# Routed experts: results weighted per slot at eviction, summed plainly, constant products moved

## The chip, the cores and the metric

The kernel is one program on one NeuronCore of a Trainium2 chip. The metric is device time in microseconds of one execution. Engines are named as the profile names them: PE (TensorE), its weight loads PEld, DVE (VectorE), ACT (ScalarE), POOL (GpSimd) and SP, which here only issues DMAs. PSUM has eight banks of 128 partitions by 512 float32.

## What is computed

A Perceiver of four layers on 1024 tokens (16 sequences of 64) of width 128, with 16 contexts of 128 tokens. Each layer is a cross attention, a self attention and a feed-forward part, all residual. The change touches the feed-forward parts of layers 0 and 1, mixtures of eight experts with two experts per token and a fixed capacity. Layer 0, cut to what matters:

```python
topv, topi = top_k(softmax(xt @ wg), 2);  topv = topv / sum(topv)
gate = topv * (pos < capacity)                     # capacity 256, pos: place in the expert's list
h = relu(disp @ w1 + b1);  y = h @ w2 + b2         # disp: [8, 256, 128], the rows sent to each expert
out = sum(gate[..., None] * y[topi, pos], axis=1)
```

Layer 1 has capacity 320 (the heaviest tokens are kept), two input products, `(x @ pre) * silu(x @ gate)`, then one output product, no biases, and weights normalised again after the capacity cut. Its result is again the sum over a token's two experts of weight times expert result.

## The kernel before, in words

Every engine has its own hand-written instruction stream; semaphores alone set the order between engines, and within one engine the order of the code is the order of work. Tokens lie as eight tiles of 128 rows in `x`. There is one routine per engine for routed experts, shared by both layers through a record `r`: `r0` (layer 0, 16 blocks of 128 slots, two per expert) and `r1` (layer 1, 20 blocks, five for two experts, the middle one shared; `r.pairs` and `r.gated` are true).

*The slot list.* `dve_slots` works out, for each of the 2 x 1024 (token, choice) pairs, the slot that it goes to, and builds one-hot matrices of its lane (`lane_hot`, L976) and its block (`block_hot`, L979 and L981), in two halves. `pe_lists` (L870) multiplies them, 8 small products per half, into PSUM bank 5; DVE turns that into `row_id`, the row number of each slot (L984 to L992), and signals POOL.

*The gates.* Right after that, DVE picks each token's two weights (L994, L997) into `gcol`.

*The experts.* POOL's `pool_routed` gathers the slots' rows from HBM with one indirect DMA per block (L841), four experts ahead, and then alternates: gather for expert e+4, scatter of expert e's results into `made` in HBM (L851). PE's `pe_routed` transposes an expert's rows (`turn`, L882), multiplies them with the first weights in four chunks of the hidden width (L308, the helper line of all such products), and one expert later with the second weights (`y`, L308). ACT copies the turned rows (L928) and applies the nonlinearity (L943 in layer 0; L938 in layer 1, where DVE then multiplies the two halves, L1021). DVE copies the results from PSUM (`rows_out`, L1009; L1012 for the part of the shared block) and signals the scatter. In layer 1 `rows_out` of an expert stands between the third and fourth hidden product of the next.

*The end.* When all scatters of a queue have landed, SP loads `made` back in eight pieces (L820). Meanwhile PE and DVE do the keys and values of the next cross attention. Then DVE adds `gcol` times row to `x`, tile by tile (L1036), 16 operations of 128 columns with a drain after every second one (L1038), and signals `x_done`. Behind it stand the norm of the next stage and PE's constant products.

*Constant products.* `pe_idle_work` (L280) issues products of constants into an unused bank; nobody reads them. Eight stand ahead of the first `turn` in `pe_routed`. In layer 0, PE first computes the expert biases times the gates (`pe_f0`: transpose of the gates L1048, ACT's copy L1061, eight products against `l0f_b2`) into banks 0 and 1 and waits (`f0_b`, 5) until DVE has added them to `x` (L1087); only then `pe_routed` begins, because the experts' first products use the same banks.

## Time and profile before

| | |
|---|---|
| median of three runs | 1007.87 us (1006.98 to 1008.04) |
| profiled execution, own time | 1004.5 us |
| its span, first to last instruction | 1002.3 us |
| mean granted TensorE clock | 0.910 |
| PE busy | 809.3 us (81%) |
| DVE busy | 646.0 us (64%) |
| ACT busy | 324.0 us (32%) |
| POOL busy | 259.9 us (26%) |

The span is what all rows count from: a time such as 101.43 is microseconds after the first instruction. Busy shares are averages over some forty stages with different limits, so each stage is read by itself.
### The profile page before, as it was taken

To read this page: it belongs to the slowest core of one execution; us is meant where nothing else is said; L and a number is where in the kernel's file an instruction comes from. 1 tells how busy PE (TensorE), PEld (TensorE's weight loads), DVE (VectorE), ACT (ScalarE), POOL (GpSimd) and SP (SyncE) were. 2 spreads that over 40 slices of the span, in tenths; PEclk is the share of its full clock that TensorE was granted. 3 is DMA by queue.
4 is the path that set the end of the run, shared out by engine and by line. 5 is a ranking of instruction groups with operands and counts; after the bars stand their busy time and mean duration, and the time that the engine had idled before them with its cause. 6 is when DMAs were issued, how large, how long until landed. Compare 5 with 4: busy or idle time off the path is not lost.

```text
span 1002.3 us, 18150 instructions
## 1 busy us (share of the span) xinstructions
PE 809.3 (81%) x6648; PEld 516.7 (52%) x6648; DVE 646.0 (64%) x1773; ACT 324.0 (32%) x748; POOL 259.9 (26%) x349
## 2 busy tenths in 40 slices
PE   5873967569585615996888899999998989987997
PEld 3442852244263502774465566666664665635664
DVE  4775047976678474334698777777776668884444
ACT  3100527926216101221333222222226953420211
POOL 1012635730170004432164000000005744510000
PEclk9995998978888756998999999999998999997999
DMA  9421420000000401312001011111101000001110
GB/s 362 179 100 40 132 66 1 2 2 1 0 2 1 168 0 29 127 59 61 1 2 34 16 40 32 38 39 39 39 9 32 4 3 2 3 1 32 32 40 21
DMA packets 26217, 44.87 MB, mean 45 GB/s; under 512 B 3616, under 2 KB 20896, under 8 KB 25120
## 3 DMA queue, kind: packets, MB, share of 16 engines
q1 hardware_dynamic: 23840, 39.16, 11.6%
q0 software_dynamic: 2304, 4.72, 1.6%
q8 instruction: 47, 0.77, 0.3%
q14 instruction: 26, 0.21, 0.1%
HBM read 34.43 MB, written 9.44 MB: 44 GB/s over the span
## 4 chain that ended last, share of the span: by engine, by line
PE 60%; DVE 20%; DVEq 6%; POOL 5%; issue 4%; ACT 4%; DMA 1%; ACTq 0%; SPq 0%; POOLq 0%
PE ps L308 54%; DVE big L1650 2%; DVEq L1647 2%; POOL work L1209 2%; PE ps L1370 2%; DVE stats L256 1%; PE ps L292 1%; POOL rstd L274 1%; DVEq L1657 1%; POOL big L1196 1%; DVE e L2044 1%; PE ps L280 1%; DVE moments L259 1%; DVE work L1488 1%; DVE et L1899 1%
## 5 line engine op out<-in xcount | busy, mean ns | idle before, releaser
L308 PE MATMUL ps<-xnt,slots 128*128 128x512 f32 x424 | 200.8, 598 | 2.0 <-DVE k L2274 1.9
L308 PEld LDWEIGHTS ps<-slots,big 128*128 128x128 f32 (+1 forms) x1168 | 150.6, 191 | 57.1 <-issue 40.2
L308 PE MATMUL ps<-slots,big 128*128 128x128 f32 (+1 forms) x1168 | 154.4, 279 | 7.2 <-DVE big L2168 4.1
L274 POOL TENSOR_TENSOR rstd<-variance,minus_half 128x4 f32<-128x4 f32 x30 | 30.7, 1023 | 374.1 <-DVE variance L261 374.1
L308 PEld LDWEIGHTS ps<-xnt,slots 128*128 128x128 f32 x424 | 73.3, 192 | 58.7 <-issue 56.1
L1979 ACT ACTIVATE work<-ps 128x512 f32<-128x512 f32 x72 | 43.0, 597 | 146.6 <-PE ps L308 146.5
L280 PE MATMUL ps<-cbs 128*128 128x512 bf16 (+1 forms) x251 | 67.4, 395 | 27.7 <-DVEq L1038 12.8
L1065 DVE SCALAR_TENSOR_TENSOR x<-ps,gcol,x 128x128 f32<-128x128 f32 x288 | 81.1, 344 | 6.6
L2168 DVE TENSOR_TENSOR big<-work,ps 128x512 f32<-128x512 f32 x72 | 49.5, 687 | 45.7 <-ACT work L1979 45.4
L308 PE MATMUL ps<-big,work 64*128 64x128 f32 (+2 forms) x320 | 56.8, 452 | 16.3 <-POOL work L1712 4.8
L280 PEld LDWEIGHTS ps<-cbs 128*128 128x128 bf16 x251 | 25.9, 111 | 60.8 <-DVE variance L261 16.0
L308 PE MATMUL ps<-work,slots 128*128 128x320 f32 (+1 forms) x192 | 55.5, 432 | 1.7 <-ACT work L928 1.2
L841 POOL DMA_INDIRECT v<-rows,row_id x32 | 30.8, 964 | 79.4 <-DVE row_id L992 70.2
L308 PE MATMUL ps<-xnt,wsb 128*128 128x512 f32 x100 | 47.1, 619 | 2.1 <-ACT xnt L303 1.1
L303 ACT COPY xnt<-ps 128x512 f32<-128x512 f32 x22 | 12.6, 586 | 109.5 <-PE ps L292 109.5
L1021 DVE TENSOR_TENSOR big<-work,ps 128x320 f32<-128x320 f32 x32 | 15.6, 487 | 50.0 <-ACT work L938 49.7
L2257 ACT ACTIVATE work<-ps 128x512 f32<-128x512 f32 x34 | 20.3, 597 | 79.9 <-PE ps L308 79.9
L851 POOL DMA_INDIRECT made<-e,row_id x36 | 35.2, 977 | 40.6 <-DVE e L1012 29.1
L308 PEld LDWEIGHTS ps<-work,slots 128*128 128x128 f32 x192 | 35.2, 196 | 15.8 <-issue 7.1
L308 PE MATMUL ps<-et,work 128*32 128x64 f32 x1536 | 37.7, 230 | 6.8 <-POOL work L1209 5.7
L308 PEld LDWEIGHTS ps<-big,work 64*128 64x128 f32 x320 | 26.1, 206 | 28.0 <-issue 16.2
L2358 DVE TENSOR_TENSOR work<-work,ps 128x512 f32<-128x512 f32 x26 | 17.9, 688 | 34.7 <-ACT work L2257 34.7
(332 smaller groups left out, 1455.8 us busy)
## 6 DMA issues: line engine op xcount, KB each, us to landing
slots<-in_l2f SPq DMA_DIRECT2D x36, 192.0 KB, 2.4
slots<-in_l1f SPq DMA_DIRECT2D x8, 768.0 KB, 4.5
slots<-in_l0f SPq DMA_DIRECT2D x8, 514.0 KB, 3.7
slots<-in_l3f SPq DMA_DIRECT2D x17, 192.0 KB, 2.4
made<-slots SPq DMA_DIRECT2D x2, 1024.0 KB, 16.2
rows<-xn SPq DMA_DIRECT2D x4, 512.0 KB, 6.0
et<-made SPq DMA_DIRECT2D x16, 128.0 KB, 2.5
rows<-slots SPq DMA_DIRECT2D x1, 1280.0 KB, 15.8
```

Source lines behind the costliest of these rows:

```text
L274: pool.tensor_tensor(rstd[:, 4 * h:4 * h + 4], variance[:, 4 * h:4 * h + 4], minus_half[:, 4 * h:4 * h + 4], ALU.pow).then_inc(rstd_ready, 1)
L280: pe.matmul(bank(7)[:, 0:width], cstb("identb"), cstb("causal")[:, 0:width], start=True, stop=True)
L308: return pe.matmul(o, lhs, rhs, start=start, stop=stop)
L841: pool.indirect_dma_start(slot_rows(b), None, r.rows, bass.IndirectOffsetOnAxis(ap=row_id[:, b:b + 1], axis=0)).then_inc(rt_back[e % 4], 16)
L851: pool.indirect_dma_start(r.made, bass.IndirectOffsetOnAxis(ap=row_id[:, b:b + 1], axis=0), data, None).then_inc(rt_made[s], 16)
L1065: return dve.scalar_tensor_tensor(x[:, t, :], src, gate, x[:, t, :], ALU.mult, ALU.add)
L1209: pool.tensor_tensor(l1_values[:, s, :].rearrange("p (j h d) -> p j h d", j=4, d=HD), v[:, b, :].rearrange("p (h d) -> p h d", d=HD).unsqu ...
L1370: last = pe.transpose(bank(4 + i // 4)[:, i % 4 * 128:i % 4 * 128 + 128], exps[:, s, 128 * i:128 * i + 128], cst("ident"))
L1647: dve.drain()
L1979: act.activation(silus[:, s % 2, :], bank(2 * (s % 2)), ACT.Silu).then_inc(f.silu, 1)
L2168: dve.tensor_tensor(h_at(s % 2, 0), silus[:, s % 2, :], bank(2 * (s % 2) + 1), ALU.mult).then_inc(f2.h, 1)
L2257: act.activation(silus[:, s % 2, :], bank(2 * (s % 2)), ACT.Silu).then_inc(f3.silu, 1)
```

## The change

The weight of a result is applied where the result leaves PSUM, slot by slot, and the final sum is then a plain addition. For that DVE makes the two weights of each token into three bfloat16 parts (so that their sum is the float32 value), spreads them over the block one-hots (`gate_hot`), and PE multiplies those with the lane one-hots (`pe_slot_gates`, 16 products of 3 x blocks columns into bank 5), after the second product of expert 0; DVE sums the three parts into `slot_gate`. In layer 0 the bias products go to banks 4 and 5, where results land later, so the wait for their addition moves from ahead of `pe_routed` to ahead of `pe_slot_gates`. The constant products are placed anew: 8 ahead of the lists, 4 between their halves, 4 behind; ahead of the first `turn` 14 in layer 1 and none in layer 0 (8 in both before). `row_id` is written directly by the last arithmetic step, without a cast behind it. `lane_hot` moves to another tile, since it must outlive the first expert.

```diff
@@ -274,10 +274,10 @@
                 pool.tensor_tensor(rstd[:, 4 * h:4 * h + 4], variance[:, 4 * h:4 * h + 4], minus_half[:, 4 * h:4 * h + 4],
                                    ALU.pow).then_inc(rstd_ready, 1)
 
-        def pe_idle_work(pe, count, width=512):
+        def pe_idle_work(pe, count, width=512, at=7):
 
             for _ in range(count):
-                pe.matmul(bank(7)[:, 0:width], cstb("identb"), cstb("causal")[:, 0:width], start=True, stop=True)
+                pe.matmul(bank(at)[:, 0:width], cstb("identb"), cstb("causal")[:, 0:width], start=True, stop=True)
 
         def pe_turn(pe, m, src, norm=None, pauses=None):
             if norm is not None:
@@ -772,12 +772,15 @@
         hots = sb("hots", [128, 2 * T, 20])
         kept = sb("kept", [128, 2 * T])
         row_id = sb("row_id", [128, 20], U32)
+        slot_gate = sb("slot_gate", [128, 20])
+        gate_part = sb("gate_part", [128, 3, 2 * T], BF16)
         slot_i = sb("slot_i", [128, 2 * T], I32)
         lane_i = sb("lane_i", [128, 2 * T], I32)
         block_i = sb("block_i", [128, 2 * T], I32)
         slot_cols = work[:, 1024:1024 + r1.slots]
-        lane_hot = big[:, 0:1024].bitcast(BF16).rearrange("p (c m) -> p c m", m=128)
-        block_hot = big[:, 1024:1344].bitcast(BF16).rearrange("p (c g) -> p c g", c=2 * T)
+        lane_hot = et[:, 1024:2048].bitcast(BF16).rearrange("p (c m) -> p c m", m=128)
+        gate_hot = big[:, 3328:3840].bitcast(BF16).rearrange("p (c g) -> p c g", c=2 * T)
+        block_hot = big[:, 1280:1600].bitcast(BF16).rearrange("p (c g) -> p c g", c=2 * T)
 
         def slot_rows(n):
 
@@ -864,11 +867,23 @@
 
         def pe_lists(pe, r):
 
+            pe_idle_work(pe, 8, at=0)
             for h in range(2):
-                pe.wait_ge(rt_hot, 2 * r.n + h + 1)
+                pe.wait_ge(rt_hot, 3 * r.n + h + 1)
                 for c in range(T * h, T * h + T):
                     last = pe.matmul(bank(5)[:, 0:2 * r.blocks], lane_hot[:, c, :], block_hot[:, c, 0:2 * r.blocks],
                                      start=(c == 0), stop=(c == 2 * T - 1))
+                if h == 0:
+                    pe_idle_work(pe, 4, at=0)
+            last.then_inc(rt_list, 1)
+            pe_idle_work(pe, 4, at=0)
+
+        def pe_slot_gates(pe, r):
+
+            pe.wait_ge(rt_hot, 3 * r.n + 3)
+            for c in range(2 * T):
+                last = pe.matmul(bank(5)[:, 0:3 * r.blocks], lane_hot[:, c, :], gate_hot[:, c, 0:3 * r.blocks],
+                                 start=(c == 0), stop=(c == 2 * T - 1))
             last.then_inc(rt_list, 1)
 
         def pe_routed(pe, r):
@@ -885,6 +900,8 @@
             def y(e):
                 s = e % 4
                 pe.wait_ge(rt_h, 32 * n + 4 * (e + 1))
+                if e == 1:
+                    pe.wait_ge(rt_rows, 8 * n + 1)
                 waitfrom(pe, rt_rows, 8 * n, e - 1)
                 for i, (at0, m, p) in enumerate(r.parts(e)):
                     for c in range(4):
@@ -893,7 +910,8 @@
                                   slots[:, s, a:a + 128], start=(c == 0), stop=(c == 3))
                 last.then_inc(rt_y, 1)
 
-            pe_idle_work(pe, 8)
+            if r.gated:
+                pe_idle_work(pe, 14, at=0)
             turn(0)
             for e in range(8):
                 s = e % 4
@@ -913,6 +931,10 @@
                     if c == 1:
                         if e:
                             y(e - 1)
+                        else:
+                            if n == 0:
+                                pe.wait_ge(f0_b, 5)
+                            pe_slot_gates(pe, r)
                         if e < 7:
                             turn(e + 1)
             y(7)
@@ -980,21 +1002,45 @@
                                   cst("column")[:, c].unsqueeze(2).to_broadcast([128, T, r.blocks]), ALU.mult)
                 dve.tensor_scalar(block_hot[:, c, r.blocks:2 * r.blocks], at, cst("one_on"), None, ALU.mult).then_inc(rt_hot, 1)
             row, spare = lg[:, 0, 0:r.blocks], lg[:, 1, 0:r.blocks]
-            dve.wait_ge(rt_list, r.n + 1)
+            dve.wait_ge(rt_list, 2 * r.n + 1)
             dve.tensor_copy(spare, bank(5)[:, r.blocks:2 * r.blocks])
             dve.drain()
             dve.scalar_tensor_tensor(row, bank(5)[:, 0:r.blocks], 128.0, spare, ALU.mult, ALU.add)
             dve.drain()
             dve.scalar_tensor_tensor(spare, row, 0.0, cst("slot_mark")[:, 0:r.blocks], ALU.is_equal, ALU.mult)
             dve.drain()
-            dve.scalar_tensor_tensor(spare, row, -1.0, spare, ALU.add, ALU.add)
-            dve.drain()
-            dve.tensor_copy(row_id[:, 0:r.blocks], spare).then_inc(rt_slots, 1)
+            dve.scalar_tensor_tensor(row_id[:, 0:r.blocks], row, -1.0, spare, ALU.add, ALU.add).then_inc(rt_slots, 1)
+
+        def dve_slot_gates(dve, r, pick):
+
             for j in range(2):
                 dve.tensor_tensor(tmp[:, :, 16 + 8 * j:24 + 8 * j], pick[j], gates[:, :, 0:8], ALU.mult)
             dve.drain()
+            rest = gcol[:, 0, :]
             for j in range(2):
-                dve.tensor_reduce(gcol[:, j, 0:T], tmp[:, :, 16 + 8 * j:24 + 8 * j], AX.X, ALU.add)
+                dve.tensor_reduce(rest[:, T * j:T * j + T], tmp[:, :, 16 + 8 * j:24 + 8 * j], AX.X, ALU.add)
+            dve.drain()
+            for i in range(3):
+                dve.tensor_copy(gate_part[:, i, :], rest)
+                dve.drain()
+                last = dve.tensor_tensor(gate_hot[:, :, r.blocks * i:r.blocks * i + r.blocks], hots[:, :, 0:r.blocks],
+                                         gate_part[:, i, :].unsqueeze(2).to_broadcast([128, 2 * T, r.blocks]), ALU.mult)
+                if i < 2:
+                    dve.tensor_tensor(rest, rest, gate_part[:, i, :], ALU.subtract)
+                    dve.drain()
+            last.then_inc(rt_hot, 1)
+
+        def dve_slot_gates_summed(dve, r):
+
+            g = r.blocks
+            dve.wait_ge(rt_list, 2 * r.n + 2)
+            parts = bank(5)[:, 0:3 * g]
+            dve.tensor_copy(slot_gate[:, 0:g], parts[:, 0:g])
+            dve.drain()
+            dve.tensor_tensor(slot_gate[:, 0:g], slot_gate[:, 0:g], parts[:, g:2 * g], ALU.add)
+            dve.drain()
+            dve.tensor_tensor(slot_gate[:, 0:g], slot_gate[:, 0:g], parts[:, 2 * g:3 * g], ALU.add)
+            dve.drain()
 
         def dve_routed(dve, r):
             n = r.n
@@ -1006,10 +1052,14 @@
                     dve.wait_ge(rt_made[s], stored(r, s, 1))
                     if r.pairs and s % 2 == 0:
                         dve.wait_ge(rt_made[s + 1], stored(r, s + 1, 1))
-                last = dve.tensor_copy(result(s)[:, 0:256], bank(4 + s % 2)[:, 0:256])
+                for i, b in enumerate(r.own_blocks(e)):
+                    last = dve.tensor_scalar(result(s)[:, 128 * i:128 * i + 128], bank(4 + s % 2)[:, 128 * i:128 * i + 128],
+                                             slot_gate[:, b:b + 1], None, ALU.mult)
                 if r.pairs:
                     at0, m, p = r.parts(e)[2]
-                    last = dve.tensor_copy(result(s - s % 2)[p:p + m, 256:384], bank(4 + s % 2)[p:p + m, 256:384])
+                    b = r.shared_block(e)
+                    last = dve.tensor_scalar(result(s - s % 2)[p:p + m, 256:384], bank(4 + s % 2)[p:p + m, 256:384],
+                                             slot_gate[p:p + m, b:b + 1], None, ALU.mult)
                 last.then_inc(rt_rows, 1)
 
             for e in range(8):
@@ -1028,14 +1078,15 @@
                 rows_out(7)
             dve_values(dve, n + 1)
             dve.drain()
-            for g in range(4):
-                dve.wait_ge(rt_got[g], 32 * (n + 1))
-                for j in range(2):
-                    for t in (2 * g, 2 * g + 1):
-                        c = T * j + t
-                        last = dve.scalar_tensor_tensor(x[:, t, :], et[:, 128 * c:128 * c + 128], gcol[:, j, t:t + 1],
-                                                        x[:, t, :], ALU.mult, ALU.add)
-                    dve.drain()
+            for j in range(2):
+                for h in range(2):
+                    if j == 0:
+                        for g in (2 * h, 2 * h + 1):
+                            dve.wait_ge(rt_got[g], 32 * (n + 1))
+                    a = N * j + 512 * h
+                    dve.tensor_tensor(x[:, 4 * h:4 * h + 4, :], x[:, 4 * h:4 * h + 4, :],
+                                      et[:, a:a + 512].rearrange("p (t d) -> p t d", d=D), ALU.add)
+                dve.drain()
             dve.nop().then_inc(x_done, 1)
 
         def pe_f0(pe, stage, m):
@@ -1048,10 +1099,9 @@
             pe.transpose(bank(7)[0:64, 0:128], xi[:, 0, 0:64], cst("ident")).then_inc(f0_b, 1)
             pe.wait_ge(f0_b, 3)
             for t in range(T):
-                last = mm(pe, bank(t // 4)[:, t % 4 * 128:t % 4 * 128 + 128], et[0:64, 0:128],
+                last = mm(pe, bank(4 + t // 4)[:, t % 4 * 128:t % 4 * 128 + 128], et[0:64, 0:128],
                           w("l0f_b2", 128 * t, 128)[0:64, :])
             last.then_inc(f0_b, 1)
-            pe.wait_ge(f0_b, 5)
             pe_routed(pe, r0)
 
         def act_f0(act, m):
@@ -1083,9 +1133,11 @@
             dve_gates(dve, 8, 2)
             dve_slots(dve, r0, [picks[:, j, :, 0:8] for j in range(2)], [place[:, T * j:T * j + T, :] for j in range(2)])
             dve.tensor_copy(xi[:, 0, 0:64].rearrange("p (t e) -> p t e", e=8), gates[:, :, 0:8]).then_inc(f0_b, 1)
+            dve_slot_gates(dve, r0, [picks[:, j, :, 0:8] for j in range(2)])
             dve.wait_ge(f0_b, 4)
-            dve.tensor_tensor(x[:, :, :], x[:, :, :], banks(0, 2, 128), ALU.add).then_inc(f0_b, 1)
-            dve.drain()
+            dve.tensor_tensor(x[:, :, :], x[:, :, :], banks(4, 2, 128), ALU.add).then_inc(f0_b, 1)
+            dve.drain()
+            dve_slot_gates_summed(dve, r0)
             dve_routed(dve, r0)
 
 
@@ -2113,6 +2165,8 @@
             dve_picks(dve, 8, 2, 1.1920929e-07)
             dve_gates(dve, 8, 2)
             dve_capacity(dve)
+            dve_slot_gates(dve, r1, [picks[:, j, :, 8:16] for j in range(2)])
+            dve_slot_gates_summed(dve, r1)
             dve_routed(dve, r1)
 
 
```

## Rows read from the trace of the kernel before

**Rows 1.** The view of the cores: span and mean granted clock.
```profile
core 0: 1002.3 us, clock 0.910
```

**Rows 2.** Chain of waits, layer 0, experts begin: start us, us, what.
```profile
91.22 0.17 DVE row_id L992
...
93.00 3.79 PE ps L308 x16
...
98.10 3.33 PE ps L280 x8
...
101.43 0.23 PE ps L882 x2
```

**Rows 3.** Timeline, layer 0: start us, us, engine, line, operation.
```profile
87.89 0.40 PE L870 MATMUL ps<-big 128*128 128x32 bf16 x8 [5.45 <-DVE big L981]
...
89.79 0.40 PE L870 MATMUL ps<-big 128*128 128x32 bf16 x8 [1.50 <-DVE big L981]
...
93.81 0.95 POOL L841 DMA_INDIRECT v<-rows,row_id  x1 [0.30 <-issue]
...
103.80 0.94 POOL L841 DMA_INDIRECT v<-rows,row_id  x1 [0.30 <-issue]
...
107.80 1.00 POOL L851 DMA_INDIRECT made<-e,row_id  x1 [3.06 <-DVE e L1009]
...
132.19 0.97 POOL L851 DMA_INDIRECT made<-e,row_id  x1 [0.30 <-issue]
...
133.67 0.96 POOL L851 DMA_INDIRECT made<-e,row_id  x1 [0.52 <-DVE e L1009]
...
137.26 3.96 SPq L820 DMA_DIRECT2D et<-made  x8
...
141.56 5.57 DVE L1036 SCALAR_TENSOR_TENSOR x<-et,gcol,x 128x128 f32<-128x128 f32 x16
```

**Rows 4.** Who waited for whom, 90 to 147: us in total, times, longest us.
```profile
POOL made L851 <- DVE e L1009: 3.6, 2, 3.1
```

**Rows 5.** Windows, loads end: us, busy per engine, PEclk, DMA share, GB/s.
```profile
143.00:143.10 0.10, 0.00 (x0) 0.00 (x0) 0.10 (x1) 0.00 (x0) 0.00 (x0) 1.00 0.08 21
...
470.80:470.90 0.10, 0.00 (x0) 0.00 (x0) 0.07 (x1) 0.00 (x0) 0.00 (x0) 0.50 0.01 0
```

**Rows 6.** The chain of waits, layer 1, start of the experts.
```profile
389.10 2.51 DMA v<-rows,row_id
...
393.22 4.61 PE ps L308 x8
...
398.19 2.15 PE ps L308 x8
```

**Rows 7.** The timeline of layer 1's experts and combine.
```profile
416.28 0.29 DVE L1012 COPY e<-ps 64x128 f32<-64x128 f32 x1
...
416.61 0.49 DVE L1021 TENSOR_TENSOR big<-work,ps 128x320 f32<-128x320 f32 x1
...
468.08 5.43 DVE L1036 SCALAR_TENSOR_TENSOR x<-et,gcol,x 128x128 f32<-128x128 f32 x16
```

**Rows 8.** Windows for TensorE's granted clock (the column PEclk).
```profile
97.60:101.00 3.40, 2.90 (x7) 1.03 (x8) 0.45 (x1) 0.00 (x0) 2.79 (x3) 0.50 0.22 58
...
394.60:398.00 3.40, 3.40 (x9) 2.12 (x8) 0.49 (x1) 0.57 (x2) 2.48 (x4) 0.50 0.19 49
...
386.00:388.00 2.00, 1.88 (x5) 0.42 (x3) 0.35 (x2) 0.00 (x0) 1.21 (x2) 0.56 0.00 0
```

**Rows 9.** Who waited for whom, 385 to 475.
```profile
PEld ps L308 <- DVE big L1021: 3.1, 8, 1.6
```

**Rows 10.** Groups of VectorE by shape: busy us, mean ns of one, idle before.
```profile
L1909 DVE TENSOR_TENSOR x<-x,xi 128x1024 f32<-128x1024 f32 x1 | 1.2, 1226 | 0.1
...
L981 DVE TENSOR_SCALAR big<-hots,cfs 128x128 bf16<-128x128 f32 x2 | 0.6, 281 | 0.0
...
L266 DVE TENSOR_SCALAR xn<-x,moments,rstd 128x128 f32<-128x128 f32 x88 | 24.5, 341 | 1.4
```

## The prediction

> **What bounds the kernel now.** I began with the cores view: one core, span 1002.3 us [rows 1]. The profiled execution took 1004.5 us, so 2.2 us lie around the span. It is 3.4 us below the 1007.87 us median of the three runs shown; I work out differences in the profiled execution and take them from the median. The change touches two short stretches, the routed experts of layer 0 (about 91 to 147 us) and of layer 1 (about 384 to 474 us), so shares of the whole page say little; I read the chain of waits of each, then the timeline.
>
> Layer 0, start: the chain [rows 2] runs from the slot list (row_id, 91.22) over a copy of the gates, the bias products (3.79 us on PE), the addition to x and eight constant products (3.33) and only then, at 101.43, to the turn of the first expert's rows. The second gather was issued at 93.81 [rows 3], and an issue lands 2.51 us later [rows 6], at 96.3. So PE, not the gathers, holds this start, by 5 us. Layer 0, middle: one expert takes PE 3.73 us, while POOL needs four indirect DMAs per expert, two gathers and two scatters, at about 1.28 us each. POOL's scatters waited for VectorE only twice [rows 4]: the first (107.80) and the last pair (133.67); a scatter at 132.19, 0.97 long, plus the usual 0.30 between two, leaves POOL free at 133.46 [rows 3]. POOL's queue is almost the bound. Layer 0, end: the results come back in eight loads issued from 137.26 on over 3.96 us, and their last packets end just after 143.0 [rows 3, 5]. The combine, 16 operations with a drain after every second, takes from 141.56 to 147.13 [rows 3] and hides the loads.
>
> Layer 1, start: the third gather is issued at 389.10 and lands 2.51 us later; that wait ends last [rows 6], while the eight constant products before it are long over. They bring the clock back within 386 to 388 (0.56, the column PEclk) but don't keep it: it is 0.50, its lower level of 1.2 GHz, in 394.6 to 398.0 [rows 8], and the first eight expert records take 4.61 us where the next eight take 2.15 [rows 6]. Middle: PE waits eight times for VectorE's hidden product [rows 9]. End: combine from 468.08 to 473.51, last packets at 470.8 to 470.9 [rows 5, 7].
>
> **Layer 0, the start.** The cast into row_id goes: one step of 0.17 and the drain behind it, 0.25 us. Against it, four constant products now stand between the two halves of pe_lists; at half clock one takes 3.33/8 = 0.42, four 1.67. The first half runs at 87.89 for 0.40, so they end at 89.96, and the second half, ready at 89.79 [rows 3], is some 0.15 late. Net the list is 0.1 earlier and the gathers land at 96.2. The eight constant products ahead of the first half fall where PE idles (from the prefix sums, 82.5, to 87.9): 3.4 us in 5.4, no cost. PE then: list done 90.35, four constant products to 92.0, then transpose and copy of the gates (0.8) and the bias products (3.79) to 96.6. That passes the gathers' 96.2, so the first turn is at 96.6, 4.8 us earlier than 101.43. The addition to x waits on nothing new and ends at 97.9, before the second product of expert 0. VectorE's gate work (the products and sums that stood there before, then three rounds of copy, broadcast product and subtraction, about 0.83 a round by steps of 0.25 to 0.33) ends near 94.7, under the bias products: hidden; without that cover it would cost its 2.5. Added on PE's path are sixteen list-like products for the slot gates, twice the 0.40 of rows 3, 0.8 us. So PE is 4.0 us earlier if the clock follows. Before, the clock was at half through 101.0 [rows 8] after PE had been mostly busy from 93 on; now PE is busy nearly without gap from 87.9, so I take it as back by the first turn. If it stays at half until 101, some 4.2 us of work take twice as long as they should: 4.0 becomes 1.9. Both ends are kept.
>
> **Layer 0, the rest.** rows_out(0) ends about 103.6, but POOL has gathers to issue until 103.80 + 0.94 − 0.1, so its first scatter starts at 104.94 instead of 107.80: 2.86 us, not 4. From there its queue is full; the last pair starts at 132.19 − 2.86 + 0.97 + 0.30 = 130.6 against 133.67, 3.1 us earlier, and rows_out(7) is ready by 129.5. The loads start at 134.2 and land at 140.1. **The combine** becomes four additions of 512 columns with two drains. The 1024-column addition lasts 1.226 [rows 10], so I take 0.6 for each that another follows and 0.7 for the last. The first runs while loads fly. The second needs the last pair of loads, so the end is landing + 0.05 + 0.6 + 0.1 (drain) + 0.6 + 0.7 = 142.2, where it was 147.2. Layer 0 gives 5.0 us. The arithmetic alone would have given 5.6 − 2.6 = 3.0 behind the 3.1; 1.1 of it is lost to landings. The weighted eviction, two operations in place of one, is hidden behind POOL here.
>
> **Layer 1.** The list is again 0.1 earlier. Constant products: four behind the lists and fourteen more. At half clock eighteen take 7.5 us, from 384.4 to 391.9; but with only eight of them the clock was back inside 386 to 388 [rows 8], and at full clock one takes half, so they end near 390 and leave PE idle 1.5 us instead of 3.8 before the rows land at 391.5. I take full clock for the first turn. Then: turn 0.55, copy and gap 0.65, the first eight records 2.15 instead of 4.61, to 394.9; slot gates 0.4; VectorE sums the three parts in three steps, 0.75, and only then multiplies the first hidden block (0.49), for which the third product waits: it starts at 396.6, not 398.19 [rows 6], 1.6 earlier. The sum on VectorE costs over 1 us on the path, the clock gives 2.7. If the clock is still half, about 1 us is lost instead. **Weighted eviction**: a 256-wide copy and a 64-row one become three operations; a one-scalar TENSOR_SCALAR of 128 columns lasts 0.28, the two-scalar one 0.34 [rows 10]. Started 0.20 apart, the three cost 0.07 more than the two copies; end to end at 0.34 each, 0.3 more. They stand just ahead of a hidden product (copy 416.28 + 0.29, product 416.61 [rows 7]) for which PE waits [rows 9]. I take 0.07, the nearer row being the one-scalar form, over seven experts 0.45; the far end is 2.2. It is not below nothing, since operations are only added. The expert loop then ends 1.15 earlier. **Combine**: last landing 470.95 − 1.15 = 469.8, plus 2.05, is 471.85 where it was 473.55: 1.7 us. One rule speaks against the change: the Trainium skill, VectorE: DVE Perf Modes, section Rules for kernel authors, says that a flush follows each operation whatever one chains, so their count is what to minimise. By it the added operation would cost 0.15 per expert rather than 0.07, and layer 1 would give 1.1.
>
> y(1) now waits for the first eviction; before, it began a microsecond after that eviction anyway. Queued behind it are the next expert's products, which need that microsecond no sooner: no cost. SP's loads of weights move with PE. Sum: 5.0 + 1.7 = 6.7 us; profiled 997.8, median 1007.9 − 6.7 = **1001.2 us**.
>
> **Rivals.** *A, the clock returns late* in one or both stretches. For: it is at half at both starts now [rows 8]. Against: denser PE work ahead of each. Price: layer 0 gives 5.0 − (3.1 − 1.9) = 3.8, layer 1 nothing: 1004.1. *B, the combine's whole gain shows*, the loads not ending last: 3.1 + 3.0 and 1.15 + 2.8 = 10.0, 997.9. Against it stand the last packets of rows 5. *C, the gathers are held up* in layer 0 by the new VectorE operations beside them (2.5 us between 91.4 and 94.7); before, VectorE idled there, so no row speaks for or against. If all of it adds: 6.7 − 2.5 = 4.2, 1003.7. The Trainium skill, SBUF — State Buffer, section SBUF: two separate sides, describes such an exclusive port pair of VectorE and GpSimd; no row here shows it. *D, slower:* the weighted eviction makes VectorE the bound of layer 1. If one such operation from PSUM with a scalar column took 0.6 us, an eviction would take 1.8 instead of 0.61; with 0.03 of slack that is 1.16 × 7 = 8.1 us in place of 0.45, so 1007.9 − 7.15 + 8.1 = 1008.9. It decides from about 0.55 us an operation on; the 128-column rows are at 0.28 and 0.34 [rows 10].
>
> **How the numbers follow.** Forecast 0.60, A 0.19, B 0.09, C 0.06, D 0.04, and 0.02 for gains that vanish in the stages behind. A measurement tells 0.2%, 2.0 us, from no change, so faster is below 1005.9. Forecast, B and C are faster, A in 0.16 of its 0.19: faster 0.91, same 0.05, slower 0.04. The range goes from B, 997.9, to A with half the far end of the eviction, 1005.0; D is outside.
>
> **What would show it.** First turn of layer 0 near 96.6, first scatter near 104.9, POOL then without waits until the last pair at 130.6; in the combine a wait on loads before the second addition and an end 2 us after the last packet. Layer 1: clock 1.00 at the first expert, third product at about 396.6, the hidden product behind the evictions 0.07 later than now. The prediction is wrong if POOL still waits often, if the clock is 0.50 at the first turns, or if an eviction operation takes over 0.4 us.

## The result and the profile after

The changed kernel takes 1005.45 us in the median of 20 runs (1000.01 to 1008.33), the kernel before 1008.25 in 20 runs on the same chips (1002.36 to 1011.21). The two medians lie 2.8 us apart; the ratio estimated from all runs is 0.9967, with an interval of 0.9953 to 0.9981, which is 3.3 us faster, between 1.9 and 4.7. The sign came as forecast, the size did not: 6.7 us were forecast. The profiled execution took 1001.27 us, its span is 999.5 where it was 1002.3 [rows 1].

The page of the changed kernel, its first lines (busy time, share of the span, instructions):

```profile
span 999.5 us, 18282 instructions
...
PE 815.8 (82%) x6695; PEld 517.9 (52%) x6710; DVE 649.6 (65%) x1785; ACT 324.6 (32%) x748; POOL 260.7 (26%) x349
```

**Layer 0.** The timeline of the changed kernel (start us, us, engine, line, operation, idle time before it and what ended that):

```profile
91.84 2.05 PE L308 MATMUL ps<-wsb,et 64*128 64x128 f32 x16 [0.35 <-ACT et L1111]
...
95.99 0.44 PE L897 MATMUL ps<-cfs,v 128*128 128x128 f32 x2 [2.10 <-DMA v<-rows,row_id]
...
99.22 2.85 PE L308 MATMUL ps<-work,slots 128*128 128x256 f32 x8
...
103.44 0.95 POOL L844 DMA_INDIRECT v<-rows,row_id  x1 [0.30 <-issue]
...
104.78 1.00 POOL L854 DMA_INDIRECT made<-e,row_id  x1 [0.39 <-DVE e L1056]
...
130.65 0.97 POOL L854 DMA_INDIRECT made<-e,row_id  x1 [0.45 <-DVE e L1056]
...
134.25 3.96 SPq L823 DMA_DIRECT2D et<-made  x8
...
138.59 0.69 DVE L1087 TENSOR_TENSOR x<-x,et 128x512 f32<-128x512 f32 x1 [0.16 <-issue]
140.70 2.06 DVE L1087 TENSOR_TENSOR x<-x,et 128x512 f32<-128x512 f32 x3 [1.42 <-DMA et<-made]
...
142.88 0.87 DVE L256 BATCH_NORM_STATS2 stats<-x 128x6 f32<-128x128 f32 x4
```

The first turn (L897) stands at 95.99 and waits for its gather; before, it stood at 101.43 behind PE's own work [rows 2]. The first scatter (L854) starts 0.39 us after POOL's last early gather has ended, at 104.78 instead of 107.80 [rows 3], where two of POOL's operations otherwise stand 0.30 apart: POOL's queue is now the floor, the earliest time that this scatter can have. Its distance to the last pair, 25.87 us, is what it was. The loads are issued at 134.25 (137.26 before), and the combine, four additions of 512 columns, ends at 142.76 (147.13 before).

Who waited for whom in layer 0 of the changed kernel, 90 to 147 (us in total, times, longest):

```profile
DVE x L1087 <- DMA et<-made: 1.4, 1, 1.4
...
POOL made L854 <- DVE e L1056: 0.8, 2, 0.4
```

POOL's waits for VectorE fell from 3.6 us [rows 4] to 0.8, and the combine has a wait that it did not have. Windows of the changed kernel (us, busy per engine, PEclk, DMA share, GB/s):

```profile
90.90:97.70 6.80, 3.80 (x24) 2.85 (x23) 4.10 (x15) 0.64 (x3) 4.60 (x5) 1.00 0.12 33
97.70:101.20 3.50, 3.50 (x25) 2.86 (x24) 0.52 (x3) 1.81 (x5) 2.59 (x4) 0.51 0.15 48
140.20:140.30 0.10, 0.00 (x0) 0.00 (x0) 0.00 (x0) 0.00 (x0) 0.00 (x0) 1.00 0.06 15
...
385.00:391.00 6.00, 4.19 (x31) 2.94 (x32) 1.42 (x5) 3.01 (x5) 4.62 (x5) 1.00 0.18 55
464.60:464.70 0.10, 0.00 (x0) 0.00 (x0) 0.00 (x0) 0.00 (x0) 0.00 (x0) 0.50 0.02 5
```

The clock is up for the bias products (2.05 us instead of 3.79 [rows 2]), falls to half at 97.7 and comes back at 101.2, so eight expert records take 2.85 us (the next expert's eight, from 103.91 on, take 1.89). The last packets move at 140.2 to 140.3 and at 464.6 to 464.7.

**Layer 1.** The timeline of the changed kernel:

```profile
385.07 0.55 PE L897 MATMUL ps<-cfs,v 128*128 128x128 f32 x3 [1.59 <-DMA v<-rows,row_id]
...
386.28 2.39 PE L308 MATMUL ps<-work,slots 128*128 128x320 f32 x8 [0.66 <-ACT work L950]
...
388.51 0.60 PE L885 MATMUL ps<-big,et 128*128 128x60 bf16 x16
...
389.15 0.18 DVE L1038 COPY slot_gate<-ps 128x20 f32<-128x20 f32 x1 [6.73 <-PE ps L885]
...
389.90 0.89 DVE L1071 TENSOR_TENSOR big<-work,ps 128x320 f32<-128x320 f32 x2
...
390.45 4.88 PE L308 MATMUL ps<-work,slots 128*128 128x320 f32 x16 [1.08 <-DVE big L1071]
...
400.59 0.60 DVE L1056 TENSOR_SCALAR e<-ps,slot_gate 128x128 f32<-128x128 f32 x2
...
408.40 0.60 DVE L1056 TENSOR_SCALAR e<-ps,slot_gate 128x128 f32<-128x128 f32 x2
...
409.02 0.36 DVE L1061 TENSOR_SCALAR e<-ps,slot_gate 64x128 f32<-64x128 f32 x1
409.40 0.49 DVE L1071 TENSOR_TENSOR big<-work,ps 128x320 f32<-128x320 f32 x1
...
452.63 0.61 DVE L1056 TENSOR_SCALAR e<-ps,slot_gate 128x128 f32<-128x128 f32 x2 [3.16 <-PE ps L308]
...
458.77 3.96 SPq L823 DMA_DIRECT2D et<-made  x8
...
463.07 0.69 DVE L1087 TENSOR_TENSOR x<-x,et 128x512 f32<-128x512 f32 x1 [1.40 <-DMA et<-made]
465.04 2.06 DVE L1087 TENSOR_TENSOR x<-x,et 128x512 f32<-128x512 f32 x3 [1.27 <-DMA et<-made]
```

The first eight records take 2.39 us, not 4.61 [rows 6]. Then the slot gates are summed (389.15 to 389.90), and only then comes the first hidden product, for which the third product on PE (390.45) waits. From 408.40 on, an eviction is followed by the hidden product a full 1.00 us after it began. Who waited for whom, layer 1 of the changed kernel, 380 to 472:

```profile
PEld ps L308 <- DVE big L1071: 5.5, 9, 1.6
```

It was 3.1 us in 8 waits [rows 9]. The trace thus shows both a gain and new waits behind it.

**How the stages are compared.** The stretches that the change does not touch vary from one execution to the next. Over the 14 profiled executions of this study the stretch from about 216 to 302 us took 83.3 to 87.8 us (in the shortest of them PE was busy for 62.1 us of it, in the longest for 66.9, while VectorE's 63 us stayed; in the changed kernel, with 83.4 us, the granted clock was 0.94 there, in e1, with 87.8 us, 0.86), that from 477 to 549 took 71.9 to 76.8, that from 550 to 753 took 203.4 to 207.3. Each of these ranges is larger than the effects sought. I therefore measure each layer's stage by itself: from the first instruction of its slot list (before: 83.65 and 377.83; after: 83.45 and 371.44) to the first norm statistics behind its combine. All numbers of this table are starts in us after that first instruction, taken from the timelines. The first turn is there the start of PE's product; a chain of waits counts it only from the end of the product before, which is why before has 101.27 here (17.62) and 101.43 in rows 2.

| kernel | L0: first turn | first scatter | loads | end | L1: first turn | first scatter | loads | end |
|---|---|---|---|---|---|---|---|---|
| before | 17.62 | 24.15 | 53.61 | 63.59 | 13.83 | 31.12 | 87.23 | 95.79 |
| after | 12.54 | 21.33 | 50.80 | 59.43 | 13.63 | 30.29 | 87.33 | 95.77 |
| b1_before_again | 17.85 | 26.91 | 56.36 | 66.33 | 13.71 | 31.08 | 87.18 | 95.74 |
| b2_before_again | 17.84 | 24.62 | 54.07 | 64.05 | 13.74 | 31.06 | 87.16 | 95.77 |
| e1_plain_eviction | 12.53 | 22.15 | 51.62 | 60.12 | 13.81 | 30.22 | 86.34 | 94.51 |
| e2_products_as_before | 15.55 | 22.94 | 52.39 | 60.85 | 13.79 | 33.11 | 90.13 | 98.41 |
| e3_combine_by_landing | 12.60 | 21.45 | 50.90 | 59.23 | 13.78 | 30.43 | 87.47 | 94.57 |
| e4_sum_late | 12.50 | 22.95 | 52.41 | 61.04 | 13.71 | 29.02 | 86.06 | 94.49 |
| e5_broadcast_eviction | 12.54 | 21.22 | 50.58 | 59.07 | 13.61 | 30.08 | 86.37 | 94.73 |
| e7_bias_banks_alone | 13.07 | 21.45 | 50.90 | 60.88 | 13.89 | 31.24 | 88.96 | 97.52 |
| e8_six_products | 15.08 | 24.28 | 53.73 | 62.29 | 13.74 | 30.40 | 87.42 | 95.80 |
| e9_four_mends | 15.05 | 22.27 | 51.73 | 60.06 | 13.66 | 28.78 | 85.07 | 92.20 |
| e10_bare_lists | 12.45 | 22.33 | 51.79 | 60.28 | 13.65 | 30.30 | 87.32 | 95.68 |
| e6_three_mends | 12.42 | 21.22 | 50.48 | 58.80 | 13.77 | 28.90 | 85.21 | 92.59 |

Before against after, profile against profile: layer 0 gives 63.59 − 59.43 = 4.2 us, layer 1 gives 0.0. The forecast had 5.0 and 1.7. So the theory for the experiments was: layer 0 works as predicted; in layer 1 the clock's gain at the start is real and three costs consume it, the sum of the gates, the three-part eviction and a combine that waits for the last landing anyway. Its rival: layer 1's stage gains nothing because the clock's gain never came, or because something behind (POOL, landings) holds it.

### The profile page after: what moved, and what is told of

It reads as the page before. It is cut to its first block, busy times and chain, and to the rows that moved or that the text cites. A ratio compares the mean times of both kernels' runs of the same rounds, so it can differ in the third digit from the quotient of the medians.

```text
span 999.5 us, 18282 instructions
## 1 busy us (share of the span) xinstructions
PE 815.8 (82%) x6695; PEld 517.9 (52%) x6710; DVE 649.6 (65%) x1785; ACT 324.6 (32%) x748; POOL 260.7 (26%) x349
## 4 chain that ended last, share of the span: by engine, by line
PE 53%; DVE 19%; ACT 7%; POOL 6%; issue 6%; DVEq 5%; DMA 2%; SPq 1%; ACTq 0%; POOLq 0%
PE ps L308 49%; ACT e L1469 3%; DVE big L1702 2%; DVEq L1699 2%; POOL work L1261 2%; PE ps L292 2%; DVE stats L256 1%; POOL rstd L274 1%; DVEq L1709 1%; POOL big L1248 1%; DVE e L2096 1%; DVE work L1540 1%; DVE moments L259 1%; DVE et L1951 1%; PE ps L280 1%
## 5 line engine op out<-in xcount | busy, mean ns | idle before, releaser
L280 PE MATMUL ps<-cbs 128*128 128x512 bf16 (+1 forms) x266 | 73.3, 400 | 27.5 <-DVEq L1089 12.2
L280 PEld LDWEIGHTS ps<-cbs 128*128 128x128 bf16 x281 | 29.1, 112 | 62.0 <-DVE variance L261 16.2
L854 POOL DMA_INDIRECT made<-e,row_id x36 | 35.3, 981 | 37.9 <-DVE e L1061 29.1
```

The costliest lines, as they stand in the source:

```text
L280: pe.matmul(bank(at)[:, 0:width], cstb("identb"), cstb("causal")[:, 0:width], start=True, stop=True)
L854: pool.indirect_dma_start(r.made, bass.IndirectOffsetOnAxis(ap=row_id[:, b:b + 1], axis=0), data, None).then_inc(rt_made[s], 16)
```

## The experiments

The kernel before, on the same chips: 1007.98 us in one run beside e1 to e4, a median of 1006.89 in 17 runs beside e5, e7, e8 and e9, and of 1009.74 in 11 runs beside b1, b2, e10 and e6. Where only one execution of a kernel was timed, a difference of 2 or 3 us in the total says nothing and the stage is read instead.

**e1: the eviction without weights.** It leaves the gates out of the results.

```diff
-                for i, b in enumerate(r.own_blocks(e)):
-                    last = dve.tensor_scalar(result(s)[:, 128 * i:128 * i + 128], bank(4 + s % 2)[:, 128 * i:128 * i + 128],
-                                             slot_gate[:, b:b + 1], None, ALU.mult)
+                last = dve.tensor_copy(result(s)[:, 0:256], bank(4 + s % 2)[:, 0:256])
...
-                    last = dve.tensor_scalar(result(s - s % 2)[p:p + m, 256:384], bank(4 + s % 2)[p:p + m, 256:384],
-                                             slot_gate[p:p + m, b:b + 1], None, ALU.mult)
+                    last = dve.tensor_copy(result(s - s % 2)[p:p + m, 256:384], bank(4 + s % 2)[p:p + m, 256:384])
```

> The changed kernel with its evictions as plain copies again (one of 256 columns, one of 64 rows in layer 1); the weights of the results are left out. Stage lengths go from the first step of the slot list to the first norm statistics behind the combine: before 63.6 us in layer 0 and 95.8 in layer 1, changed kernel 59.4 and 95.8. Theory (layer 1 lost its gain to the weighted evictions, 0.26 us each in odd experts, and to the last one in front of the scatters): layer 1 falls by 0.9 to 1.2, to 94.7, layer 0 by at most 0.2. Rival (evictions are hidden, the clock or the loads took the gain): layer 1 stays within 0.2 of 95.8.

1005.15 us in one run. Layer 1's stage is 94.51, 1.26 shorter than after's 95.77. The timeline of this kernel, one eviction of layer 1:

```profile
404.11 0.42 DVE L1055 COPY e<-ps 128x256 f32<-128x256 f32 x1
...
411.89 0.42 DVE L1055 COPY e<-ps 128x256 f32<-128x256 f32 x1
...
412.32 0.29 DVE L1059 COPY e<-ps 64x128 f32<-64x128 f32 x1
412.65 0.49 DVE L1068 TENSOR_TENSOR big<-work,ps 128x320 f32<-128x320 f32 x1
```

From the eviction's start to the hidden product it takes 0.76 us, with weights 1.00 (408.40 to 409.40 above): 0.24 per expert where 0.07 was forecast. 0.99 of the 1.26 us are there when the loads are issued (87.33 against 86.34), although this execution's first turn stood 0.18 later. Counted from the first eviction to the loads, e1 takes 57.01 us (from 404.11), the changed kernel 58.18 (from 400.59) and the kernel before, with its own copies, 56.99, from this line of its timeline:

```profile
408.07 0.42 DVE L1009 COPY e<-ps 128x256 f32<-128x256 f32 x1
```

The weighted evictions thus cost the path 1.17 us, and nothing else behind the first of them costs anything that shows, the new wait of `y(1)` included. Layer 0's end moved by +0.7 the other way with its first scatter, a movement that b1 and e10 below show to be its own variation.

**e2: the constant products as before.** Eight ahead of the first turn in both layers, none in the lists, everything else as in the changed kernel.

```diff
-            pe_idle_work(pe, 8, at=0)
...
-                if h == 0:
-                    pe_idle_work(pe, 4, at=0)
             last.then_inc(rt_list, 1)
-            pe_idle_work(pe, 4, at=0)
...
-            if r.gated:
-                pe_idle_work(pe, 14, at=0)
+            pe_idle_work(pe, 8, at=0)
             turn(0)
```

> The changed kernel with the constant products as they were: eight ahead of the first turn in both layers, none around the lists. Theory (the new placement keeps the clock up at the start of layer 1, and in layer 0 PE is late by whatever stands ahead of its first turn): the first eight expert records of layer 1 take 4.6 us instead of 2.4 and the stage 98.0; layer 0 grows by 2 to 2.5, to about 61.7. Rival (the clock comes back by itself once the list products run, the moved products bring nothing): both stages within 0.3 of 59.4 and 95.8.

1004.49 us in one run. Layer 1's stage grows by 2.64, to 98.41, and the timeline of this kernel shows where:

```profile
389.71 4.61 PE L308 MATMUL ps<-work,slots 128*128 128x320 f32 x8 [0.66 <-ACT work L945]
```

The first eight records are back at 4.61 us. So the clock's gain in layer 1 did come, and it was 2.6 us of stage; the rival's first half falls. Layer 0 loses 1.4, about as much as it varies by itself.

**e3: the combine by landing.** Each quarter is added as soon as its own loads are in.

```diff
-            for j in range(2):
-                for h in range(2):
-                    if j == 0:
-                        for g in (2 * h, 2 * h + 1):
-                            dve.wait_ge(rt_got[g], 32 * (n + 1))
-                    a = N * j + 512 * h
...
-                dve.drain()
+            for g in range(4):
+                dve.wait_ge(rt_got[g], 32 * (n + 1))
+                for j in range(2):
+                    a = N * j + 256 * g
...
+                    dve.drain()
```

> The changed kernel with its combine as eight additions of 256 columns, each pair waiting for its own pair of loads. Theory (the combine waits for the last loads and then still has three 512-column additions to do, 2.06 us): only two additions of 256 columns, some 0.9 us, stand behind the last landing, so both stages lose 1.1 to 1.2: 58.3 and 94.6. Rival (VectorE's work sets the end, more operations cost more): both stages grow by 0.3 to 0.8.

1003.39 us in one run. Layer 1's stage is 1.20 shorter (94.57); behind the issue of the loads it takes 7.10 us where the changed kernel takes 8.44, and the loads themselves were 0.14 later. In the timeline of this kernel the eight additions of 256 columns begin before the last landing (the last packets move at 466.5 to 466.6):

```profile
464.00 3.98 DVE L1085 TENSOR_TENSOR x<-x,et 128x256 f32<-128x256 f32 x8
```

In layer 0 the same edit brings 0.2 to 0.3 (8.63 to 8.33 behind the loads). There VectorE's additions of the projections (L387) end only 4.2 us after the loads are issued (133.61 to 137.80 in this kernel), in layer 1 2.9 us after (461.00 to 463.91), so the eight pieces, 3.9 us of work, begin too late to win more.

**e4: the gates summed behind the second hidden product.** In layer 1 alone.

```diff
+                        if c == 1 and not e:
+                            dve_slot_gates_summed(dve, r)
                         if c == 2 and e:
...
-            dve_slot_gates_summed(dve, r1)
             dve_routed(dve, r1)
```

> The changed kernel; in layer 1 the three-step sum of the slot weights runs after the second hidden product of expert 0 instead of ahead of the first. Theory (the sum stands on the path: PE's third product waited 1.3 us for the first hidden product): the third product starts some 1.0 us earlier against the list, stage 94.8 in layer 1, layer 0 unchanged. Rival (something later, such as POOL's queue or the loads, absorbs it): the third product is earlier but the stage stays at 95.8.

1002.64 us in one run. Layer 1's stage is 1.28 shorter (94.49); its first hidden product stands 16.74 us after the stage's start instead of 18.46. The timeline of this kernel shows the hidden product now ahead of the sum:

```profile
392.51 0.49 DVE L1071 TENSOR_TENSOR big<-work,ps 128x320 f32<-128x320 f32 x1 [5.82 <-ACT work L960]
392.92 0.60 PE L885 MATMUL ps<-big,et 128*128 128x60 bf16 x16
...
394.00 0.17 DVE L1038 COPY slot_gate<-ps 128x20 f32<-128x20 f32 x1
```

Layer 0, whose code is the changed kernel's, came out at 61.04, 1.6 longer: its clock stood at half until 105.6, but for 88.6 to 92.0. A single profile of layer 0 is thus no measurement of 1 us; b1, b2 and e10 below were made for this.

**e5: one product for the two own blocks,** with the gates broadcast over the columns.

```diff
-                for i, b in enumerate(r.own_blocks(e)):
-                    last = dve.tensor_scalar(result(s)[:, 128 * i:128 * i + 128], bank(4 + s % 2)[:, 128 * i:128 * i + 128],
-                                             slot_gate[:, b:b + 1], None, ALU.mult)
+                b = r.own_blocks(e)[0]
+                last = dve.tensor_tensor(result(s)[:, 0:256].rearrange("p (i d) -> p i d", d=D),
+                                         bank(4 + s % 2)[:, 0:256].rearrange("p (i d) -> p i d", d=D),
+                                         slot_gate[:, b:b + 2].unsqueeze(2).to_broadcast([128, 2, D]), ALU.mult)
```

> The changed kernel with the two 128-column weighted evictions of an expert as one product of 256 columns against the two weights, broadcast. Theory (the eviction costs by its number of operations and by their starts, 0.6 us for two scalar ones against 0.42 for one copy): the one product costs what the copy cost, so layer 1 falls from 95.8 to about 94.6, as with plain copies (94.5); layer 0 by at most 0.2 at the same clock. Rival (it is the weight operand, read beside PSUM, that costs): layer 1 stays at 95.6 to 95.8.

995.81 us in one run, the fastest single execution of the study; its span (993.7) is 5.8 us below the changed kernel's, of which the two stages make 1.4 and the untouched stretches the rest. The stage of layer 1 is what counts: 94.73, 1.04 shorter, nearly all that e1 had won by leaving the weights out; the operation of the shared block is still weighted. The groups of the changed kernel (busy us, mean ns of one, idle before), 400 to 460 us:

```profile
L1056 DVE TENSOR_SCALAR e<-ps,slot_gate 128x128 f32<-128x128 f32 x16 | 4.8, 344 | 3.2 <-PE ps L308 3.2
...
L1061 DVE TENSOR_SCALAR e<-ps,slot_gate 64x128 f32<-64x128 f32 x8 | 2.8, 345 | 0.1
```

and of e6, which has the same eviction as e5:

```profile
L1056 DVE TENSOR_TENSOR e<-ps,slot_gate 128x256 f32<-128x256 f32 x8 | 3.4, 419 | 3.2 <-PE ps L308 3.2
```

One product of 256 columns lasts 419 ns, as much as the plain copy; two of 128 last 0.60 from the first's start to the second's end.

**e7: the bias products in the results' banks, and nothing else** of the change, on the kernel before (layer 0's eight constant products go, since their place goes).

```diff
-            pe_idle_work(pe, 8)
+            if r.gated:
+                pe_idle_work(pe, 8)
             turn(0)
...
                             y(e - 1)
+                        elif n == 0:
+                            pe.wait_ge(f0_b, 5)
...
-                last = mm(pe, bank(t // 4)[:, t % 4 * 128:t % 4 * 128 + 128], et[0:64, 0:128],
+                last = mm(pe, bank(4 + t // 4)[:, t % 4 * 128:t % 4 * 128 + 128], et[0:64, 0:128],
...
-            pe.wait_ge(f0_b, 5)
             pe_routed(pe, r0)
```

> The kernel before with one part of the change: layer 0's bias products go to banks 4 and 5, the wait for their addition moves behind the second product of expert 0, and the eight constant products ahead of the first turn go, in layer 0 only. Theory (PE's start was held by this chain; what the clock then takes back is 1 to 2 us): first turn at 13.2 us after the list's start instead of 17.4, first scatter at 22.3 to 23.0 instead of 24.15, the same distance earlier for the loads, stage 62.0 to 62.6 instead of 63.6; layer 1 stays at 95.8. Rival (POOL's queue is what counts from here and the gathers' end sets it): first scatter at 21.3, stage 60.9.

1004.55 us in one run. The first turn of layer 0 stands at 13.07, as soon as the bias products are done, and the first scatter at 21.45, 0.1 from the changed kernel's 21.33, although the bias products here ran at half clock (3.78 us). The timeline of this kernel:

```profile
105.07 1.00 POOL L851 DMA_INDIRECT made<-e,row_id  x1 [0.33 <-DVE e L1012]
...
459.35 0.97 POOL L851 DMA_INDIRECT made<-e,row_id  x1 [0.30 <-issue]
...
463.28 3.97 SPq L820 DMA_DIRECT2D et<-made  x8
```

In this one execution the part alone gives, against the first profile of before, the whole of what the start of layer 0 has to give, 2.7 us: POOL's gathers end at the same place, and the scatter stands right behind them. The rest of layer 0's gain is the combine: behind the loads this kernel needs 9.98 us and the changed one 8.63. In layer 1 the last scatter ended at 460.32 and the loads were issued 2.96 us later; in the changed kernel it is 1.35 (457.41 to 458.77). SP waits there for the scatters' landing, so one landed 1.6 us late, in this execution alone of the fourteen, and that is this kernel's 97.52.

**e8: six constant products ahead of layer 0's first turn,** to keep the clock up through the first expert.

```diff
-            if r.gated:
-                pe_idle_work(pe, 14, at=0)
+            pe_idle_work(pe, 14 if r.gated else 6, at=0)
```

> The changed kernel with six constant products behind layer 0's bias products, in the 2 us in which PE waits for the first gather. Layer 0 so far: stage 59.4 and 59.2 where the first scatter came at 21.4, 60.1 to 61.0 where it came at 22.2 to 22.9, always with the first turn at 12.5 and a clock of 0.50 in part of the first expert. Theory (the half clock of the first expert is what layer 0 falls short of the forecast): the clock is 1.00 from the first turn on, the first scatter comes at 21.2 to 21.3, where POOL's gathers end, and the stage is 59.2 to 59.4. Rival (the clock falls whatever stands in the gap): first scatter at 21.5 to 23.0, stage 59.5 to 61.0, spread as before. Layer 1 unchanged, 95.8.

1003.15 us in one run. The clock of 1.00 from the first turn on did not come. Windows of this kernel:

```profile
88.00:99.00 11.00, 9.88 (x39) 5.78 (x39) 5.31 (x20) 0.63 (x2) 6.26 (x7) 0.50 0.10 30
99.00:102.50 3.50, 3.50 (x24) 2.82 (x24) 0.52 (x3) 1.32 (x3) 2.59 (x4) 0.50 0.19 56
```

PE was busy for 9.88 of 11 us and the clock stayed at half throughout. It was at half already before the six products, so this run does not show whether they would hold a clock that is up. The products, too, ran at half clock, pushed the first turn from 12.54 to 15.08, and in the timeline POOL waited for them:

```profile
106.75 1.00 POOL L854 DMA_INDIRECT made<-e,row_id  x1 [3.35 <-DVE e L1055]
```

The stage is 62.29, 2.9 longer than after's.

**e9: all four edits** (e3, e4, e5 and e8's six products on the changed kernel).

> The changed kernel with all four edits: one broadcast product per eviction pair, the late sum of the slot weights in layer 1, the combine by landings, the six constant products in layer 0. Theory (the four costs are separate): layer 0 loses 1.0 to 1.2 for the combine and what the clock gave away, stage 58.1 to 58.4; layer 1 loses 1.2 + 1.2 + 1.2, stage 92.2 to 92.6. Against the kernel before that is 5.3 + 3.4 = 8.7 us, ratio 0.991. Rival (they share one slack, POOL's queue and the loads): layer 1 at 93.5 or more, ratio 0.994.

Median 1000.68 us of 12 runs, before 1006.89 of 17: 0.9946, interval 0.9925 to 0.9967. Layer 1's stage is 92.20, 3.6 shorter than after's. Layer 0's is 60.06, with the first turn at 15.05 behind the six products; e6, without them, has 58.80.

**b1 and b2: the kernel before, profiled twice more,** to learn how much a stage repeats.

> The kernel before, profiled once more, to see how far its own two stages and the untouched stretches move from one execution to the next. Theory (the clock's return falls differently in each execution): layer 0 within 62.0 to 65.0, layer 1 within 95.0 to 97.6, and the untouched stretches differ by 1 to 4 us from the first profile. Rival (stages repeat, the spread of the runs comes from elsewhere): 63.6 and 95.8 to within 0.2.

> The same kernel and the same expectation a second time, so that a mean of three profiles stands on the side of before.

1011.71 and 1005.16 us. Layer 1's stage repeats to 0.05 us (95.79, 95.74, 95.77), and in the three kernels that have the changed kernel's code there it does so to 0.12 (after 95.77, e8 95.80, e10 95.68). Layer 0's does not: 63.59, 66.33, 64.05. A window of b1 shows why:

```profile
97.00:107.30 10.30, 8.20 (x21) 5.19 (x23) 1.09 (x1) 2.48 (x6) 5.96 (x7) 0.50 0.16 45
```

Its clock came back at 107.4, not at 101.0 [rows 8], and the first scatter stood 2.8 us later; everything behind it follows rigidly (29.3 to 29.5 us to the loads in every kernel). Between the changed kernel and e4 the same thing is worth 1.6.

**e10: layer 0's lists without the sixteen constant products.**

```diff
-            pe_idle_work(pe, 8, at=0)
+            if r.gated:
+                pe_idle_work(pe, 8, at=0)
...
-                if h == 0:
+                if h == 0 and r.gated:
                     pe_idle_work(pe, 4, at=0)
             last.then_inc(rt_list, 1)
-            pe_idle_work(pe, 4, at=0)
+            if r.gated:
+                pe_idle_work(pe, 4, at=0)
```

> The changed kernel without any constant product in layer 0's lists (layer 1 keeps its own). In all kernels so far the clock of layer 0's start came back between 99 and 106 us, whatever stood in the lists. Theory (these sixteen products bring layer 0 nothing): first turn at 12.5 to 13.0, first scatter at 21.3 to 23.0, stage 59.3 to 61.0, as in the kernels that have them. Rival (they bring the clock back during the bias products, which makes the first turn early): first turn at 13.2 or later, first scatter 1 us later than the mean of 21.8, at 22.8 or more.

1005.22 us in one run. The first turn is at 12.45 and the end at 60.28, inside what five profiles with the changed kernel's products in layer 0 show (59.07 to 61.04 with after, e1, e3, e4 and e5). These sixteen products bring layer 0 nothing that shows in this one execution.

**e6: late sum, broadcast eviction, combine by landing** (e4, e5 and e3 on the changed kernel).

> The changed kernel with the broadcast eviction, the late sum in layer 1 and the combine by landings, without the six constant products that made layer 0 late. Theory (the three are separate and cost nothing in layer 0): layer 0 between 58.0 and 59.8 by its clock, layer 1 at 92.2; against before, layer 0 4.5 and layer 1 3.6 us, ratio 0.992. Rival (the second-hand effect on the clock of later stages takes part of it back): the two stages as said, but a ratio of 0.995 or more.

Median 1000.92 us of 6 runs (999.38 to 1003.46), before 1009.74 of 11 (1003.15 to 1013.83): 0.9931, interval 0.9906 to 0.9955. Its best estimate of 7.0 us (4.5 to 9.5) is twice the change's. It is faster than the kernel before; against the changed kernel it was not timed side by side, and the two intervals just touch (0.9953 and 0.9955). The stage of layer 1, which repeated to 0.05 in three executions of before, is 3.2 shorter than in both kernels. Alone the three had given 1.28, 1.04 and 1.20, together 3.5.

## Why the prediction was wrong

**Layer 0, start: right in its main step, the cap by POOL.** First turn at 95.99 (forecast 96.6), first scatter 104.78 (104.94), last pair 130.65 (130.6), loads 134.25 (134.2). 0.2 us of these times come from the stage's own start, 83.45 where it was 83.65; from there the loads are 2.81 earlier, not 3.1. The argument that POOL's queue caps PE's 4 us at 2.86 held: the first scatter never comes before 21.2, and in after, e3, e5, e6 and e7 it stands at 21.2 to 21.5. It is a floor and no guarantee: in e1 and e4, with the same code up to the first eviction, the scatter waited for the results until 22.15 and 22.95. The first turn had another reason than forecast: PE had ended the bias products at 93.89 and waited for the gather. The clock did not follow as assumed: it was up earlier than thought, for the bias products, and then at half from 97.7 to 101.2, over the first expert. POOL's floor hid that in this execution; in e4, with the clock back only at 105.6, it did not. "If the clock follows" was treated as a matter of PE's density, and e8, at half clock with PE busy for 9.88 of 11 us, shows that density does not settle it. Rival C is out: with VectorE's new operations beside them (91.83 to 94.39) the second and third gather lasted 0.99 and 0.95 us, where it was 0.95 and 0.94, and the second landed in 2.56.

**Layer 0, combine: right in mechanism, 0.55 too good.** The wait on the landings came as forecast. The term "landing + 0.05" was the error: from the last packets (140.2 to 140.3) to the addition (140.70) it is 0.4, and the last packets came 0.15 later than said. Behind the loads the gain is 9.98 − 8.63 = 1.35, not 1.9. Layer 0 gave 4.2 (2.81 and 1.35), or, with the means of the executions at hand (64.66 over three of before; 59.99 over after, e1, e4, e5 and e10), 4.7. One of the three of before is b1 with its late clock; without it the means give 3.8.

**Layer 1: wrong, 0.0 instead of 1.7.** Forecast and measured, in its own steps:

| step | forecast | measured, and by what |
|---|---|---|
| clock up for the first experts | +2.7 | +2.64 (e2 against after) |
| sum of the slot gates ahead of the first hidden product | over −1 | −1.28 (e4) |
| sixteen products for the slot gates | −0.4 | −0.44 (388.51 to 388.95) |
| so the third product earlier by | 1.6 | 1.18 (20.19 to 19.01 after the stage's start) |
| loop and last eviction | −0.45 | −1.28 (from 1.18 ahead there to 0.10 behind at the loads), of it −1.17 by the evictions (e1) |
| combine, behind the loads | +0.55 | +0.12 (8.56 to 8.44) |
| sum of the last three | 1.7 | 0.0 |

The third product of before is taken from its timeline, 398.02, as the changed kernel's 390.45 is; the forecast counted from 398.19, where the chain has it [rows 6]:

```profile
398.02 1.24 PE L308 MATMUL ps<-work,slots 128*128 128x320 f32 x4
```

The step that failed first, and the largest within layer 1, is the price of the weighted eviction: 0.45 us was forecast and 1.17 came. The prediction took 0.07 per expert "the nearer row being the one-scalar form" of 0.28 us [rows 10]. That row reads SBUF and writes bf16; from PSUM to float the operation lasts 344 ns, the value of the other row of that group, which had been named as the far end. Which of the differences makes the 0.06 is not shown; the plain copy of 64 rows from PSUM takes 0.29 [rows 7] where the weighted one takes 345 ns. With two in a row taking 0.60 and the third another 0.36, the hidden product stands 0.24 later, near the far end's 0.3. On the path that became 1.17 us of the 2.2 allowed, since from turn to turn (405.97, 414.02, 421.94 in the timeline) the experts take 8.05 and 7.92 us in alternation where they took 7.81 and 7.89: in every second one the extra time lies beside PE's own work. The last eviction, with nothing beside it, adds its full 0.26 (1.04 us from its first operation to PE's next product, 452.63 to 453.67, where e7 with the old copies has 0.78). By the rule cited from the Trainium skill (VectorE: DVE Perf Modes, section Rules for kernel authors: minimise the number of chained operations) the prediction had put 0.15 on it, and the trace came out beyond it on that side. e5 bears the rule out, since one operation in place of two gave back 1.04 us with the same arithmetic. The prediction let one favourable row outvote a rule and a second row.

The second step that failed is the combine, and over both layers it is the larger one: 0.55 in layer 0 and 0.43 in layer 1, together 0.98 of the 2.5 us that the two stages fell short, against 0.83 in the loop of layer 1, 0.42 at its start and 0.29 at the start of layer 0. For layer 1 the forecast took the old kernel's distance from landing to end and replaced it by 2.05; measured, it is 2.4 (464.7 to 467.10). The old combine ended 2.6 behind its last packets [rows 5, 7], since it had been adding meanwhile. Four long additions that start only when half or all of the loads are in give up that overlap: e3, which adds smaller pieces by landing, ends 1.20 us earlier. VectorE's combine fell from 5.43 us of work to 2.75, the path by 0.1. Of the rival theory this part holds: the landings do end the stage.

**The rivals.** A's number, 1004.1, lies nearest to the result, but by luck and not for its reason: the clock was at its upper level over layer 1's start, and in layer 0 its fall over the first expert held the first scatter for only 0.39 us where 0.30 is usual. B is refuted by the waits on the loads, D by 344 ns against the 550 from which it decides. None of them had a small cost repeated at each expert together with a landing.

**What stays open.** Layer 0's stage gives 4.2 (profile against profile), 4.7 (means) or 3.8 us (means without b1), layer 1's nothing, and the runs give 3.3 with 1.9 to 4.7. That fits, and a difference of 0.5 to 1.4 us may lie in the untouched stretches, in layer 0's clock or in nothing; no experiment here resolves it. Nor is it settled what brings layer 0's clock back: with the same code it came between 99.3 and 105.6 (after, e1, e3, e4, e5 and e6, whose code is the same up to the first eviction), with the code before between 101.0 and 107.4 (before, b1, b2).

## What to carry to other kernels

Price an added operation by a row that is like it in operation, source memory and type, and when rows of 0.28 and 0.34 both stand near, let the dearer one carry the forecast's sum if the operation repeats ahead of a wait. Work that was hidden under landings is worth only what lies behind the last landing; making it shorter helps little unless it is also cut to the landings' own pieces. When untouched stretches wander by more than the effect, compare the stage from its first instruction to the first instruction behind it, in several executions, and ask the total only for the sign.

## What the hardware showed that was not expected

TensorE's clock did not follow PE's busy time in the way the prediction assumed: it was at its upper level while PE was busy for 3.80 of 6.80 us (after, 90.9 to 97.7) and at half while PE was busy for 9.88 of 11.00 us (e8) or 8.20 of 10.30 (b1). In layer 1, with the changed kernel's products, it was at its upper level before the first turn in every profile.

A VectorE product from PSUM with the gates broadcast over 256 columns costs 419 ns, the same as a copy of 256 columns, so the weighting is free in that form and costs 0.18 us in two halves (0.60 against 0.42). From the last packets of the loads to the start of the waiting addition it took 0.4 us in both layers. And one scatter landed 1.6 us late in a single execution (e7), which looks like an effect of the edit until the queue's rows are read.
